# Another order of the nodes over the partitions in a two-layer graph network

## What was changed

Node 128t+p was on partition p in tile t; now node 8p+t is. A whole graph's rows then lie as 8 consecutive rows (4096 B) on each partition in DRAM, half a graph as 2048 B. A tile of the adjacency has the rows 8p+t, each 4096 B, 32768 B apart. The mask's columns are put into the new order while ScalarE converts them, by a read with steps of 8 elements (32 B); the one-hot rows that turn the pooled maxima of the first graph are read likewise. Lists sorted by count keep the old layout when they are loaded back.

```diff
         def rows_of(t):
+            return t.rearrange("(p t) c -> p t c", p=P)
+
+        def sorted_rows(t):
             return t.rearrange("(t p) c -> p t c", p=P)
+
+        def by_tile(v):
+            return v.rearrange("p (q t) -> p t q", t=T)
...
-                    sp.dma_start(adj_t[:, t % 2, :], adj[l, t * P:(t + 1) * P, :]).then_inc(ADJ[t % 2], 16)
+                    sp.dma_start(adj_t[:, t % 2, :], adj[l, :, :].rearrange("(p t) n -> t p n", t=T)[t, :, :]).then_inc(ADJ[t % 2], 16)
...
-                pool.iota(node_i[:, :], pattern=[[P, T]], base=0, channel_multiplier=1)
+                pool.iota(node_i[:, :], pattern=[[1, T]], base=0, channel_multiplier=T)
...
-                    pool.dma_start(lsorted[:, k, :, :], rows_of(lists[k])).then_inc(s_lists_in, 16)
+                    pool.dma_start(lsorted[:, k, :, :], sorted_rows(lists[k])).then_inc(s_lists_in, 16)
...
-                    ch.step(nc.vector.tensor_scalar(turn[:, t % 2, :], prio[:, :], cnt[:, t:t + 1], None, ALU.is_equal))
+                    ch.step(nc.vector.tensor_scalar(turn[:, t % 2, :].rearrange("p (t q) -> p t q", t=T), by_tile(prio[:, :]), cnt[:, t:t + 1], None, ALU.is_equal))
...
-                    act.dma_start(adj_m[:, :], adj[f, t * P:(t + 1) * P, :]).then_inc(s_mask_in, 16)
+                    act.dma_start(adj_m[:, :], adj[f, :, :].rearrange("(p t) n -> t p n", t=T)[t, :, :]).then_inc(s_mask_in, 16)
...
-                    nc.scalar.activation(m1[:, t, :], adj_m[:, :], ACT.Relu).then_inc(s_m1_ready, 1)
+                    nc.scalar.activation(m1[:, t, :].rearrange("p (t q) -> p t q", t=T), by_tile(adj_m[:, :]), ACT.Relu).then_inc(s_m1_ready, 1)
```

## The program it belongs to

```
h = max(layernorm(x), 0)
idx = first 25 neighbours of each node in adj; agg = max over h[idx]
x = x + relu(concat(h, agg) @ W + b)
h = max(layernorm(x), 0)
allowed = (adj > 0) | (adj.T > 0) | eye
attn = softmax(where(allowed, q k^T / 4, -inf)); x' = layernorm(h + (attn v) Wo^T + bo)
x = x + layernorm(x' + relu(x' W1^T + b1) W2^T + b2)
```

## Baseline

| | before |
|---|---|
| median of 3 runs | 1279.54 us (1278.65 to 1280.36) |
| profiled execution, its own time | 1283.82 us |
| its span | 1281.3 us |
| TensorE busy | 1057.4 us (83%) |
| ScalarE busy | 806.6 us (63%) |
| VectorE busy | 789.1 us (62%) |
| GpSimd busy | 734.4 us (57%) |
| DMA packets | 104372, 144.33 MB |
| granted TensorE clock, mean | 0.943 |

### Its profile

How to read it: one execution, slowest core, us unless ns; L and a number is a source line. 1 busy time by engine, 2 the same in 40 slices (tenths; PEclk the granted TensorE clock), 3 DMA queues, 4 the chain that set the end, 5 groups by cost and what they waited for, 6 DMA issues and landing times.

```text
span 1281.3 us, 29291 instructions
## 1 busy us (share of the span) xinstructions
PE 1057.4 (83%) x11014; PEld 408.9 (32%) x11014; DVE 789.1 (62%) x3052; ACT 806.6 (63%) x1031; POOL 734.4 (57%) x743
## 2 busy tenths in 40 slices
PE   0126686888985849999999999999999999999874
PEld 0012331243321313333433333434343334333222
DVE  8856877667786356778777867786345434122323
ACT  2130256677763737778777877787778777875541
POOL 4776677567774677776777677767775730000000
PEclk9986788899996969999999999999999999999996
DMA  6743337626544325472538354824272322000000
GB/s 198 251 116 102 102 106 192 205 75 148 144 151 134 76 75 147 135 208 74 156 127 185 98 149 135 214 68 113 76 167 52 111 90 68 15 7 10 10 9 8
DMA packets 104372, 144.33 MB, mean 113 GB/s; under 512 B 18104, under 2 KB 76992, under 8 KB 104192
## 3 DMA queue, kind: packets, MB, share of 16 engines
q1 hardware_dynamic: 68352, 62.67, 15.8%
q0 software_dynamic: 22816, 44.61, 15.4%
q10 hardware_dynamic: 13024, 34.75, 8.4%
HBM read 124.65 MB, written 12.85 MB: 107 GB/s over the span
## 4 chain that ended last, share of the span: by engine, by line
PE 49%; DVE 13%; ACT 12%; POOL 11%; issue 9%; DMA 5%; DVEq 1%; SPq 0%; POOLq 0%; ACTq 0%
PE sc L1612 15%; ACT probs L1397 10%; PE cb L1632 9%; POOL nb_low L660 6%; PE sc L1616 5%; PE m L1689 3%; POOL nb_low L680 3%; PE m L1697 3%; DMA nb_low<-h_rows,lsorted 2%; PE m L1518 2%; DVE agg L957 2%; PE sc L1654 2%; DVE cand L790 1%; DMA adj_m<-in_adj_dram 1%; PE m L1541 1%
## 5 line engine op out<-in xcount | busy, mean ns | idle before, releaser
L1397 ACT ACTIVATE probs<-sc 128x1024 f32<-128x1024 f32 x512 | 496.5, 1022 | 240.3 <-PE sc L1616 233.2
L660 POOL DMA_INDIRECT nb_low<-h_rows,lsorted x474 | 470.1, 992 | 188.2 <-issue 135.0
L1632 PE MATMUL cb<-probs,va 128*17 128x512 f32 x2048 | 274.5, 608 | 4.6 <-issue 3.6
L957 DVE TENSOR_REDUCE agg<-nb_low 128x128 f32<-128x1024 f32 (+6 forms) x64 | 115.2, 1799 | 123.6 <-DMA nb_low<-h_rows,lsorted 90.7
L1612 PE MATMUL sc<-q_near,k_g 32*128 32x512 f32 x1024 | 150.4, 658 | 24.6 <-ACT probs L1397 21.4
L1612 PE MATMUL sc<-q_far,k_g 32*128 32x512 f32 x1024 | 149.7, 652 | 19.3 <-ACT probs L1397 18.3
L1616 PE MATMUL sc<-barred,negident 32*32 32x512 bf16 x4096 | 113.5, 391 | 2.1 <-issue 2.1
L790 DVE MAX8 cand<-keys 128x8 f16<-128x128 f16 x512 | 105.3, 278 | 2.2
L680 POOL DMA_INDIRECT nb_low<-h_rows,first_lists x80 | 82.2, 1028 | 41.6 <-issue 23.2
L1616 PEld LDWEIGHTS sc<-barred,negident 32*32 32x32 bf16 x4096 | 35.5, 88 | 202.1 <-issue 202.1
L1413 ACT ACTIVATE m<-adj_m 128x1024 bf16<-128x1024 int32 x64 | 67.8, 1059 | 39.3 <-DMA adj_m<-in_adj_dram 39.2
(11 more groups left out here) (182 smaller groups left out, 1423.5 us busy)
## 6 DMA issues: line engine op xcount, KB each, us to landing
adj_t<-in_adj_dram SPq DMA_DIRECT2D x64, 512.0 KB
adj_m<-in_adj_dram ACTq DMA_DIRECT2D x64, 512.0 KB
nb_low<-h_rows,lsorted POOLq DMA_INDIRECT x474
xh<-in_x_dram SPq DMA_DIRECT2D x8, 512.0 KB
h_rows<-xh SPq DMA_DIRECT2D x8, 512.0 KB
hl<-h_rows SPq DMA_DIRECT2D x8, 512.0 KB
x<-in_x_dram SPq DMA_DIRECT2D x16, 256.0 KB
out_dram<-h2T SPq DMA_DIRECT2D x16, 256.0 KB
```

Source lines behind the costliest of these rows:

```text
L660: pool.indirect_dma_start(out=dst, out_offset=None, in_=h_rows[0:(f + 1) * (N + 1), :], in_offset=bass.IndirectOffsetOnAxis(ap=lsorted[:, ...
L957: ch.link(nc.vector.tensor_reduce(a, first.rearrange("p k c -> p c k"), AX.X, ALU.max))
L1397: nc.scalar.activation(probs[:, i % 2, 2 * pair:2 * pair + 2, :], sc[:, 2 * pair:2 * pair + 2, :], ACT.Exp, scale=SCALE).then_inc(s_probs, 1)
L1632: last = nc.tensor.matmul(cb[a * SPAN:a * SPAN + VW, :], va[:, u % 2, a, kt, :], probs[:, i % 2, a, :], start=(kt == 0), stop=(kt == T - 1))
```

## Forecast, written ahead of the run

The loop was taken as bound by ScalarE early and TensorE later. The sum was 1279.5 + 18 (longer mask conversions) - 4 (larger row transfers) = 1293 us, range 1270 to 1309; slower had 0.54.

## Measured

New time over old: 1.0219, so slower.

The changed kernel is slower: 1307.49 us median (1305.26 to 1310.29, 8 runs) against 1279.62 us (1278.65 to 1280.73, 8 runs), a ratio of 1.0219 with a 95% interval of 1.0208 to 1.0230. The profiled execution took 1307.6 us, with a span of 1304.8 us.

What follows compares the result with a forecast made beforehand.

Steps and rivals of the forecast that it cites:

- ScalarE would pay for a read in steps: Mask conversion: elements 32 B apart, priced at VectorE's 1.81 ns each, make one conversion about 1.85 us, 0.8 us more.
- The part of it on the path: Attention loop: of 45 us more ScalarE time in 56 conversions, 40%, 18 us, was put on the path.
- Where it would lie on the path: Attention loop: more of the 18 us early, where it waits for ScalarE, less where TensorE is full.
- the gain from larger row transfers: First loads and ScalarE's 39.3 us of waits for adj_m: about 4 us of freed transfer reaches the end.
- The freed transfer time in the rows' queue: Queue with rows and small pieces: larger row transfers free 0.7% of the span, 8 us of transfer.
- small pieces of 512 B are barely dearer per byte: DMA queues: rows and small pieces take 0.26% of the span per MB, against 0.24% for 4096 B rows.

## Afterwards

### Why the time was longer, and where the prediction was right and wrong

The main cause of the 27.9 us (1307.49 against 1279.62 us) is one instruction. ScalarE turns int32 adjacency tiles into the bf16 mask, and to put the columns into the new order it now reads them 32 B apart. That takes 2069 ns instead of 1059 ns for 1024 elements. It was shown from both sides: the changed kernel with this read put back in order took 1282.61 us, and the kernel before with only this read made strided took 1301.79 us (the kernel before took 1280.01 us beside them). The read thus cost 21.8 to 24.9 us. It reached the end through TensorE, whose waits for the exponentials rose from 39.7 to 62.4 us. The Trainium skill, "SBUF — State Buffer", section "Specifications (TRN2)", has SBUF in lines of 16 bytes and wants at least two accesses to a line for full bandwidth. The traces agree in the main: 1059 ns in order (four elements to a line), 1130 ns at 8 B (two), 2069 ns at 32 B (one); by the page the middle one would have been free.

Point by point:

- That ScalarE would pay for a read in steps was right in kind. It was inferred from VectorE, whose reductions over strided reads took 1.81 ns an element. The size was too small: forecast were 0.8 us more for one conversion, measured 1.01 us, 2.02 ns an element.
- The part of it on the path was put at 40%. Between the changed kernel and the one with the read in order lie 1307.49 - 1282.61 = 24.9 us, and 56 conversions inside attention grew by 56 x 1.01 = 56.6 us. That is 44%; the kernel before with only the read made strided gives 21.8 us, 38%. Both are near the forecast. The rest went into time in which ScalarE had been waiting for scores: such waits fell from 233.2 to 185.4 us, while its waits for adjacency tiles inside attention rose from 8.1 to 18.8 us. Where a step had slack, it was as long as before (4.34 and 4.35 us); where two conversions stood in neighbouring steps, the second step grew from 4.33 to 5.77 us.
- Where it would lie on the path was forecast the wrong way round: more of it early, where the loop was said to wait for ScalarE, and less later, where TensorE is full. In the early part of attention, over 16 conversions, the kernel grew by 5.8 us while ScalarE's work grew by 16.2 (36%); over the 39 behind them, where TensorE had been busy for 561.89 of 576.44 us, it grew by 20.6 while ScalarE's work grew by 38.9 (53%). TensorE's waits for the exponentials rose from 20.1 to 27.1 us in the one and from 9.6 to 25.2 us in the other. The kernel before with only the read made strided shows the same, 4.1 and 15.9 us. Early on, the chain of waits is led by other work: in the stretch from 320 to 450 us of the kernel before, 23.3% of it are GpSimd's gathers of neighbour rows and 23.9% issue. So that the 40% came out nearly right as an average was in part luck.
- The forecast of the whole was less than half of what came, and two terms of its sum failed, about equally. One is the length of the conversion, above. The other is the gain from larger row transfers, set at 4 us. The freed transfer time in the rows' queue was sized well (202 us before, 193 us after, where 8 us were forecast), but the queue with the mask's adjacency tiles, whose rows now lie 32768 B apart, took about 112 us instead of 108, which the forecast didn't count. And of the freed time 4 us were to reach the end, and none did. With the read in order and all transfers changed the kernel took 1282.61 us against 1280.01 us, 0.03% to 0.33% slower. ScalarE's waits for the adjacency tiles, which the gain was to come from, were 45.6 us there and 39.2 us before. What the remaining 2.6 us are was not isolated. The one-hot rows on VectorE, read in steps of 16 B, rose from 752 to 1132 ns each, 3.0 us for all eight, but attention didn't begin later for it (first exponentials at 165.2 us, before at 167.0 us).
- The forecast was 13.4 us over 1279.62 us, and 27.9 us came. Of the missing 14.5 us the transfers are 6.6 (forecast a gain of 4, measured a loss of 2.6) and the conversions 6.9 (forecast 18, measured 24.9): 5.2 for their length (0.21 us x 56 x 0.44) and about 1.8 for the share on the path. The last 1.0 us is mostly rounding in the forecast's sum (1279.5 + 18 - 4 is 1293.5, written as 1293) and the 0.4 us by which the kernel before was slower beside the later runs. From the other side, with 21.8 us for the read alone, the conversions miss by 3.8 us and all the rest by more, so the split is known to about 3 us only.
- That small pieces of 512 B are barely dearer per byte was right: the same 62.67 MB took 193 us in 28288 packets and 202 us in 68352. The Trainium skill, "DMA: Bandwidth & Descriptors", in its opening table, gives 512 B as the least transfer for line rate. The trace agrees with that: 512 B was already enough, and eight times as much brought little.

A longer conversion can also delay the next load into the single buffer, since that load starts only when the conversion is over. Moving conversions out of neighbouring steps took those waits from 18.8 to 1.0 us inside attention, yet the changed kernel gained only 2.5 us (1305.01 us), and the gap to the kernel before with the same steps moved was still 19.3 us. So most of the loss is ScalarE's time between the exponentials, not the load. That gap is smaller than 27.9 us mainly because the kernel before lost 5.7 us by the move, and why it did stays open.

### What to carry to other kernels

A layout that makes transfers tidier has to be paid where some engine puts the order right again: find that instruction, and price its access by the distance of neighbouring elements before counting the transfer's gain. If row pieces already have 512 B and the queues aren't full, larger ones are worth little. An engine that shows 60% busy over the whole of a kernel still passes on part of what it is given (here 38 to 44%). And a stretch in which its partner is nearly full isn't safe for new work: here it passed on more (53%) than the stretch with more idle time (36%).

### What the runs showed of the hardware

- ScalarE writing 1024 bf16 elements 256 B apart, from a read in order, took 4786 ns, 4.7 ns an element, more than twice the read at 32 B (2069 ns) and 4.5 times the plain conversion (1059 ns). The access wrote 128 runs of 8 elements, and whether the distance or the short runs cost the time isn't separated. In the kernel it cost more than its own length inside attention: 56 conversions of 2.72 us more are 152 us, and the time rose by 1501.83 - 1307.49 = 194 us. 18 us of the rest are a later start of attention, behind the first eight conversions (first exponentials at 183.2 us, not 165.2). The mean granted clock of TensorE was 0.898 in that profile and 0.948 in that of the changed kernel, and TensorE's busy time for the same instructions rose from 1058.2 to 1129.8 us; that can be a part of what is left.
- VectorE reading 1024 fp16 elements 16 B apart, and writing them in order as f32, took 1132 ns in place of 752 ns.
- ScalarE reading 1024 int32 elements took 1059 ns in order, 1130 ns in steps of 8 B and 2069 ns in steps of 32 B.
